# The last layer's two attentions as one pipeline of 16 batches, its normalization folded into weights and a factor per token

## The edit

One attention call handles 16 batches: batches 0 to 7 use the weights of attention 2, batches 8 to 15 those of attention 3 (`layer_of`). The norm between them is gone. Its shift goes into a bias: the projection of ln1_b by the unscaled weights is computed in the fold phase and added to q and k in their eviction, and to the output before the last projection for v. Its scale ln1_w is multiplied into the weights. Its division by the standard deviation becomes a factor per token, which is worked out in the fold phase from the variance that is already there, and applied where q, k and v leave PSUM; for that the evictions of these batches are cut in two, one for each tile of 128 tokens. The mean of xn is taken as zero. xT is read by both halves as the first norm left it. The ring, the counts and the loop bounds go by the 16 batches.

```diff
-        def ring_order():
+        def ring_order(batches):
             order = [("T", 0, 0), ("T", 0, 1)] + [("S1", 0, p) for p in range(LEAD)]
-            for b in range(BATCH):
+            for b in range(batches):
                 for k in range(PAIRS):
                     order.append(("S2", b, k))
                     b1, p1 = divmod(PAIRS * b + k + LEAD, PAIRS)
-                    if b1 < BATCH:
...
+                    if b1 < batches:
                         order.append(("S1", b1, p1))
-                    if k in (1, 5) and b + 1 < BATCH:
+                    if k in (1, 5) and b + 1 < batches:
                         order.append(("T", b + 1, k // 4))
             return order
 
         LEAD = 5
-        RING = ring_order()
-        RING_AT = {use: i for i, use in enumerate(RING)}
-
-        def slot_of(kind, b, i):
-            return 2 * (RING_AT[kind, b, i] % 3)
+        RING = {n: ring_order(n) for n in (BATCH, 2 * BATCH)}
+        RING_AT = {n: {use: i for i, use in enumerate(RING[n])} for n in RING}
+
+        def batches_of(a):
+
+            return 2 * BATCH if a == 2 else BATCH
+
+        def slot_of(a, kind, b, i):
+            return 2 * (RING_AT[batches_of(a)][kind, b, i] % 3)
...
+        bv3 = sb("bv3", [P, 1])
+        lg2 = sb("lg2", [P, TILES, 16])
...
-            dict(w=col(region_b, PACK3, "wqkv2"), bias=None, bv=None,
+            dict(w=col(region_b, PACK3, "wqkv2"), bias=lg2.rearrange("p a b -> p (a b)"), bv=bv3[:, :],
...
+        def layer_of(a, b):
+
+            return ATT[a + b // BATCH], b % BATCH
...
         def project_dve(dve, a, b):
-            A = ATT[a]
+            A, own_b = layer_of(a, b)
             if b > 1:
                 z_done(dve, a, b - 2)
             dve.wait_ge(proj_done, 8 * a + b + 1)
             dst = qkf[:, b % 2, :].rearrange("p (w s c) -> p w s c", w=2, s=2)
             src = bank7[:, :].rearrange("p (s w c) -> p w s c", w=2, s=2)
-            if A["bias"] is None:
+            if A is ATT[3]:
+                bias = A["bias"].rearrange("p (w c) -> p w c", w=2)
+                for t in range(TPB):
+                    n = 2 * own_b + t
+                    ins = nc.vector.scalar_tensor_tensor(out=dst[:, :, t, :], in0=src[:, :, t, :], scalar=rs[:, n:n + 1],
+                                                         in1=bias, op0=ALU.mult, op1=ALU.add)
+                ins.then_inc(qk_evac, 1)
+            elif A["bias"] is None:
                 nc.vector.tensor_copy(dst, src).then_inc(qk_evac, 1)
...
+            if A is ATT[3]:
+                for t in range(TPB):
+                    at = 2 * own_b + t
+                    ins = nc.scalar.activation(Vaug[:, b % 2, t, :].rearrange("p (h c) -> p h c", c=32)[:, :, 0:HD],
+                                               bank[:, t * P:(t + 1) * P].rearrange("p (h c) -> p h c", c=HD),
+                                               ACT.Copy, scale=rs[:, at:at + 1])
+                ins.then_inc(v_evac, 1)
+                return
...
+            nc.tensor.matmul(bank7[:, 0:2 * P], R("ln1b").to_broadcast([P, P]), R("wqkv2")[:, 0:2 * P], start=True,
+                             stop=True)
+            nc.tensor.matmul(bank7[:, 2 * P:2 * P + 1], R("wqkv2")[:, 2 * P:3 * P], R("ln1b"), start=True,
                              stop=True).then_inc(pe_out, 1)
...
+        def second_scale_dve(dve, own, c, eps):
+
+            g = nc.vector
+
+            def step(ins):
+                own.inc(ins)
+                own.wait(dve)
+
+            step(g.tensor_tensor(nt[:, :], rs[:, :], rs[:, :], ALU.mult))
+            step(g.tensor_tensor(nt[:, :], nt[:, :], mv[:, :, 1], ALU.mult))
+            g.tensor_scalar(ve[:, :], nt[:, :], eps, None, ALU.add).then_inc(dve_out, 1)
+            dve.wait_ge(act_out, c["act_out"] + 1)
+            step(g.reciprocal(rs[:, :], sd[:, :]))
+            step(g.tensor_tensor(nt[:, :], ve[:, :], rs[:, :], ALU.mult))
+            step(g.tensor_tensor(nt[:, :], nt[:, :], rs[:, :], ALU.mult))
+            step(g.tensor_scalar(nt[:, :], nt[:, :], -0.5, 1.5, ALU.mult, ALU.add))
+            step(g.tensor_tensor(rs[:, :], rs[:, :], nt[:, :], ALU.mult))
+            c["dve_out"] += 1
+            c["act_out"] += 1
+
+        def fold_act(act, c):
+
+            act.wait_ge(dve_out, c["dve_out"] + 1)
+            nc.scalar.activation(sd[:, :], ve[:, :], ACT.Sqrt).then_inc(act_out, 1)
+            c["dve_out"] += 1
+            c["act_out"] += 1
+            c["pe_out"] += 1
+
+        def fold_dve(dve, own, c):
+            second_scale_dve(dve, own, c, 1e-5)
             dve.wait_ge(pe_out, c["pe_out"] + 1)
+            nc.vector.tensor_copy(lg2[:, :, :].rearrange("p a b -> p (a b)"), bank7[:, 0:2 * P])
+            nc.vector.tensor_copy(bv3[:, :], bank7[:, 2 * P:2 * P + 1])
+            nc.vector.tensor_scalar(col(region_b, PACK3, "wqkv2"), col(region_b, PACK3, "wqkv2"),
+                                    col(region_b, PACK3, "ln1w"), None, ALU.mult)
             nc.vector.tensor_copy(r3[:, 0:256], bank6[:, 0:256])
             nc.vector.tensor_copy(r3[:, 384:640], bank6[:, 256:512])
             nc.vector.tensor_copy(r3[:, 256:384], col(region_b, PACK3, "wv"))
...
-            ("norm", xn, y, False, 1e-5, (w3("ln1w"), w3("ln1b"))), ("attention", 3),
             ("norm", z, y, False, 1e-5, (w3("ln2w"), w3("ln2b"))), ("route", 2), ("sorted", 2),
```

More of the change, by code:

```diff
@@ L265, in build @@
         lg = sb("lg", [P, TILES, 16])
-        lg2 = sb("lg2", [P, TILES, 16])
         cand = sb("cand", [P, TILES, 16])
@@ L407, in head_rows @@
             return slice(SLOT * h, SLOT * h + SLOT)
+        def layer_of(a, b):
+            return ATT[a + b // BATCH], b % BATCH
         def project_qk_pe(pe, a, b):
+            A, own_b = layer_of(a, b)
             for t in range(TPB):
-                ins = nc.tensor.matmul(bank7[:, t * SEQ:(t + 1) * SEQ], xT[:, (2 * b + t) * P:(2 * b + t + 1) * P],
-                                       ATT[a]["w"][:, 0:2 * P], start=True, stop=True)
+                at = (2 * own_b + t) * P
+                ins = nc.tensor.matmul(bank7[:, t * SEQ:(t + 1) * SEQ], xT[:, at:at + P], A["w"][:, 0:2 * P],
+                                       start=True, stop=True)
             ins.then_inc(proj_done, 1)
         def project_v_pe(pe, a, b, bank):
+            A, own_b = layer_of(a, b)
             for t in range(TPB):
-                ins = nc.tensor.matmul(bank[:, t * P:(t + 1) * P], xT[:, (2 * b + t) * P:(2 * b + t + 1) * P],
-                                       ATT[a]["w"][:, 2 * P:3 * P], start=True, stop=True)
+                at = (2 * own_b + t) * P
+                ins = nc.tensor.matmul(bank[:, t * P:(t + 1) * P], xT[:, at:at + P], A["w"][:, 2 * P:3 * P],
+                                       start=True, stop=True)
             ins.then_inc(vproj_done, 1)
         def project_dve(dve, a, b):
-            A = ATT[a]
+            A, own_b = layer_of(a, b)
             if b > 1:
@@ L488, in attention_pool @@
                 bo = ATT[a]["bo"].unsqueeze(1).to_broadcast([P, 2, P])
-            for b in range(1, BATCH):
+            for b in range(1, batches_of(a)):
                 pool.wait_ge(qk_evac, 8 * a + b + 1)
@@ L493, in attention_pool @@
                     split(nc.gpsimd, pool, own, b, w, z_ready, res[:, w, :])
-                if ATT[a]["bo"] is not None:
+                if layer_of(a, b)[0]["bo"] is not None:
                     for c in ((0, 1) if b == 1 else (b,)):
@@ L511, in slot_free @@
             def slot_free(kind, b, i):
-                at = RING_AT[kind, b, i]
+                at = RING_AT[batches_of(a)][kind, b, i]
                 if at < 3:
                     return
-                was, b0, i0 = RING[at - 3]
+                was, b0, i0 = RING[batches_of(a)][at - 3]
                 if was == "T":
@@ L526, in T @@
                 slot_free("T", b, h)
-                s = slot_of("T", b, h)
+                s = slot_of(a, "T", b, h)
                 if h == 0:
@@ L542, in S1 @@
                 slot_free("S1", b, p)
-                s = slot_of("S1", b, p)
+                s = slot_of(a, "S1", b, p)
                 if p % 4 == 0:
@@ L578, in S2 @@
                 slot_free("S2", b, p)
-                s = slot_of("S2", b, p)
+                s = slot_of(a, "S2", b, p)
                 pe.wait_ge(q2_evac, 4 * B + p // 2 + 1)
@@ L637, in project_out @@
                 for t in range(TPB):
-                    ins = nc.tensor.matmul(bank6[:, t * P:(t + 1) * P], onT[:, t * P:(t + 1) * P], A["wo"],
+                    ins = nc.tensor.matmul(bank6[:, t * P:(t + 1) * P], onT[:, t * P:(t + 1) * P], layer_of(a, b)[0]["wo"],
                                            start=True, stop=True)
@@ L645, in scores @@
                 b1, p1 = divmod(PAIRS * b + k + LEAD, PAIRS)
-                if b1 < BATCH:
+                if b1 < batches_of(a):
                     S1(b1, p1)
@@ L659, in attention_pe @@
             S1(0, 4)
```

(52 more changed lines are left out.)

## The program it belongs to

```python
def _layernorm(x, w, b):
    m = jnp.mean(x, axis=-1, keepdims=True)
    v = jnp.mean(jnp.square(x - m), axis=-1, keepdims=True)
    return (x - m) * jax.lax.rsqrt(v + EPS) * w + b          # EPS = 1e-5
...
def _L3_ffn_ref(x, ...):
    x = x + _msa(_layernorm(x, ln1_w, ln1_b), w_qkv, w_proj)     # 16 heads of 8
    x = x + _moe_mlp(_layernorm(x, ln2_w, ln2_b), gate_w, gate_b, w1, w2)
    return x
...
xn = _layernorm(x, axis=-1)
x = x + _L3_attn_ref(xn, w_qkv, b_qkv, w_fc, b_fc) + _L3_ffn_ref(xn, ...)
```

## Where the time went without the edit

| | before |
|---|---|
| time, median of 3 runs | 1235.2 us (1235.03 to 1236.74) |
| the profiled execution, its time and its span | 1235.42 us, 1233.6 us |
| PE, DVE, ACT, POOL busy over the span | 74%, 62%, 49%, 33% |
| 1020 to 1040 us (attention 3): PE, DVE, ACT busy, granted clock | 19.53, 18.17, 16.37 us, 1.00 |
| 940 to 960 us (drain, norm, start): PE, DVE, ACT busy, granted clock | 9.12, 12.22, 7.08 us, 0.66 |
| 960 to 980 us (start of attention 3): PE, DVE, ACT busy, granted clock | 12.27, 15.49, 8.68 us, 0.66 |

### One profiled run, no edit

One profiled execution on the slowest core, in us unless ns is written; L12 is line 12 of the kernel. 1 busy time (PEld: TensorE's weight loads), 2 busy tenths in 40 slices (PEclk: granted clock), 3 DMA queues, 4 the chain that ended last, 5 costly groups with the idle time before them and its releaser, 6 DMA issues. The chain is left out here.

```text
span 1233.6 us, 25962 instructions
## 1 busy us (share of the span) xinstructions
PE 914.4 (74%) x9190; PEld 670.9 (54%) x9190; DVE 758.8 (62%) x1807; ACT 603.5 (49%) x989; POOL 409.6 (33%) x625
## 2 busy tenths in 40 slices
PE   2499997824999989902698698589996699963590
PEld 2356656713666659901477577455653466532590
DVE  4589983456777644414646545579985799954250
ACT  1178884412566663301143445268885488861130
POOL 1446521342655605563001000144420433302424
PEclk9589998955999998955799899779998799995795
DMA  9000001240000002224000000000000000000122
GB/s 359 28 14 15 10 2 52 80 169 0 21 15 23 18 2 77 81 53 181 0 1 1 1 1 0 0 1 2 2 2 1 2 2 2 2 1 15 57 60 71
DMA packets 39043, 43.84 MB, mean 36 GB/s; under 512 B 5152, under 2 KB 35616, under 8 KB 38432
## 3 DMA queue, kind: packets, MB, share of 16 engines
q1 hardware_dynamic: 21744, 28.14, 6.5%
q0 software_dynamic: 4096, 8.40, 2.3%
q10 hardware_dynamic: 13104, 5.97, 1.7%
HBM read 28.73 MB, written 13.76 MB: 34 GB/s over the span
## 5 line engine op out<-in xcount | busy, mean ns | idle before, releaser
L842 ACT ACTIVATE work<-ring 128x1024 f32<-128x1024 f32 (+1 forms) x256 | 249.1, 973 | 80.4 <-PE ring L584 50.0
L738 DVE TENSOR_REDUCE mrow<-ring 128x4 f32<-128x1024 f32 x192 | 233.5, 1218 | 34.9 <-PE ring L552 34.9
L612 PE MATMUL bank<-work,Vaug 128*32 128x256 f32 (+1 forms) x2048 | 132.1, 371 | 1.9 <-DVE work L759 1.5
L458 POOL CAST Z<-work 128x512 bf16<-128x512 f32 (+1 forms) x120 | 79.8, 665 | 160.4 <-DVE work L433 86.7
L386 PE MATMUL ring<-common,xn 128*128 128x128 f32 x64 | 14.3, 415 | 105.4 <-DVE xn L326 105.4
L534 PE MATMUL ring<-identb,Z 128*128 128x128 bf16 x1024 | 76.4, 235 | 18.7 <-DVE Z L455 18.4
L831 ACT ACTIVATE work<-bank 128x512 bf16<-128x512 bf16 x128 | 76.4, 597 | 15.1 <-PE bank L571 14.7
L534 PEld LDWEIGHTS ring<-identb,Z 128*128 128x128 bf16 x1024 | 66.2, 106 | 30.6 <-DVE Z L455 20.6
L612 PEld LDWEIGHTS bank<-work,Vaug 128*32 128x32 f32 x2048 | 64.2, 109 | 32.2 <-issue 3.6
L386 PEld LDWEIGHTS ring<-common,xn 128*128 128x128 f32 x64 | 12.8, 220 | 106.1 <-issue 105.9
L461 POOL MEMSET Z<- 128x64 bf16 x28 | 4.9, 175 | 182.4 <-PE bank L571 182.4
(11 more groups left out here) (314 smaller groups left out, 2156.7 us busy)
## 6 DMA issues: line engine op xcount, KB each, us to landing
work<-sorted_in SPq DMA_DIRECT2D x91, 64.0 KB, 1.9
sorted_out<-work ACTq DMA_DIRECT2D x91, 64.0 KB, 1.6
region_b<-in_pack SPq DMA_DIRECT2D x1, 4747.5 KB, 13.9
region_a<-in_pack SPq DMA_DIRECT2D x1, 4242.0 KB, 14.0
region_a<-in_pack SPq DMA_DIRECT2D x1, 3598.0 KB, 14.1
region_b<-in_pack SPq DMA_DIRECT2D x1, 3332.5 KB, 22.4
sorted_in<-z SPq DMA_DIRECT2D x2, 1024.0 KB, 18.3
out<-x SPq DMA_DIRECT2D x1, 1024.0 KB, 6.2
```

The source lines that it names most:

```text
L458: return g.tensor_copy(dst, src.unsqueeze(2).to_broadcast([P, R, count, HD]))
L612: ins = nc.tensor.matmul(bank6[32 * j:32 * j + 32, g * SEQ + from_q:(g + 1) * SEQ], Vaug[:, b % 2, t, 32 * head:32 * head + 32], PT[:, PT_ ...
L738: g.tensor_reduce(mrow[:, p, :], ring[:, s:s + 2, :].rearrange("p h (t n) -> p (h t) n", t=2), AX_X, ALU.max).then_inc(red_done, 1)
L842: g.activation(PT[:, PT_SLOT[p], :].rearrange("p (h n) -> p h n", h=2)[:, :, 0:width], ring[:, s:s + 2, 0:width], ACT.Exp, scale=SC).then_ ...
```

## Measured

Change in run time: -2.4%.

| | before | after |
|---|---|---|
| median | 1235.97 us (4 runs) | 1206.81 us (1204.94 to 1210.25, 4 runs) |
| profiled execution, its span | 1235.42 us, 1233.6 us | 1204.94 us, 1203.2 us |
| PE, DVE, ACT, POOL busy over the span | 74%, 62%, 49%, 33% | 75%, 62%, 50%, 34% |
| last V eviction of attention 2, of attention 3 | 924.03, 1085.47 us | 923.87, 1053.58 us |

The ratio of the times is 0.9762, with a 95% interval of 0.9744 to 0.978: the kernel is faster by 27 to 32 us. The median of before comes out 0.8 us above the one it was predicted from; the ratio leaves out the slowest of its four runs, 1260.57 us, as it is 2% above the others.

A forecast was written before the change was run, and what follows sets the result against it. The prediction took the batch period, 15.52 us with TensorE busy 19.53 of 20 us, to bound the kernel inside the attentions. Sum: 1235.2 - 37.3 + 2.3 + 1.5 = 1201.7 us, 8 times in 10 between 1197.5 and 1206.5.

The forecast's parts named there:

- the gap between the attentions: Between the last layer's two attentions: nothing is full while two batches drain, the norm runs alone and the second pipeline fills.
- the time per batch: Inside both attentions: one V eviction every 15.52 us, so the same two batches lie eight periods, 124.2 us, apart when merged.
- 37.3 us given back: Between the two attentions' last V evictions: 161.5 us apart before, 124.2 us in one pipeline, all of the saving on the path.
- left the first attention as it was: End of batch 15 and all behind it: claimed to stay as they are, with the first attention's last V eviction at 924.03 us.
- The fold stage: Ahead of the attentions: one more float32 projection, a column matmul, a PSUM copy, a scaling and small VectorE steps; 2.3 us added.
- The chain for the factor per token: In the fold stage: a chain of small VectorE steps, with most of the added work claimed hidden under TensorE.
- The evictions cut in two: Second layer's batches: about 0.2 us more each on VectorE and ScalarE per batch; 1.5 us for eight batches.
- the two multiply-adds: Per batch of the second layer, on eviction: two multiply-adds of 0.44 us replace one copy of 0.69 us.
- an even chance that it shows: Second layer's evictions: VectorE and ScalarE have a little room, so the extra shows "as likely as not".
- The strongest way to slower: Merged attention: granted clock doesn't last through 250 us of unbroken work; five slow batches give 1241 us; held unlikely, slower 0.02.
- price of a batch at the lower level: At the lower clock: score matmuls take 0.61 in place of 0.39 us, so a batch takes some 7.8 us more.

## Looking back

### Why the prediction was wrong

Predicted were 1201.7 us (1197.5 to 1206.5), measured 1206.81 us. Direction and mechanism held: the gain is the gap between the attentions. One term was mis-sized, the time per batch, and with it the time lies 0.3 us above the range.

**What the change gave, and the main cause.** The kernel got faster by 27 to 32 us because the second attention's batches now follow the first's in a full pipeline. A V eviction is the copy of a batch's projected V out of PSUM, once per batch. The last V evictions of the two attentions were 161.44 us apart and are 129.71 us apart, 31.7 us less. With the normalization folded but the two attentions still run one after the other, the distance was 150.90 us: the norm phase was 10.5 us of the gain (11.9 us at the boundary, less 1.4 us in the second attention, whose evictions are cut in two), and draining one pipeline and filling the next 21.2 us, two thirds. With TensorE kept busy by matmuls that nobody reads in the gap of the kernel before, the distance fell by 3.7 us, so at least that much of the gap was the lower granted clock (0.66 from 940 to 980 us).

**The period of a batch (the step that failed).** The prediction took 15.52 us as the time per batch, from two neighbouring V evictions at 908.51 and 924.03 us, and so eight periods as 124.2 us and 37.3 us given back. Those two were the last of the first attention. All periods of a full pipeline were 16.12 us in the kernel before; only the last of each pipeline is 15.52 us, as no batch comes two behind whose q and k would be projected. With the projections of q and k left out of the merged kernel all periods of the full pipeline were 15.5 us (15.52 to 15.58); with GpSimd's splits of q and k left out they stayed at 16.12 and 16.31 us. Between the two last V evictions of the merged kernel that short period occurs once in the eight, not eight times: 7 x 16.12 + 15.52 = 128.4 us, so 33.1 us are given back, 4.2 us less than predicted. The prediction also left the first attention as it was, but its last period becomes a full one, 0.6 us more. Together they are 4.8 of the 5.1 us that the prediction was off.

**The fold stage.** Put at 2.3 us, measured 1.77 us (4.95 against 3.18 us). The chain for the factor per token was hidden under TensorE, as predicted.

**The evictions cut in two.** Put at 1.5 us for eight batches, measured 1.5 us: with whole evictions and no factor per token the distance was 128.37 in place of 129.71 us, 1.3 us less, and the period ahead of it 16.11 in place of 16.31 us. The prediction had the two multiply-adds at 0.44 us each; together they took 0.87 us, where the copy or addition took 0.69 us. An estimate from the Trainium skill ("VectorE: DVE Perf Modes", the section on the TRN2 errata: 120 cycles and one per element from PSUM, at 0.96 GHz) would be 0.78 us for two of 256 elements and 0.66 us for one of 512; the trace has more for both, and decides. That the sum came out was partly luck: the prediction gave both VectorE and ScalarE about 0.2 us per batch and an even chance that it shows. VectorE's 0.18 us showed in every period, since TensorE waited for that eviction, and ScalarE's longer V eviction (0.63 for 0.38 us) cost nothing, since nothing waited for it.

**The clock.** The strongest way to slower was that the full clock wouldn't last through 250 us of unbroken work. It did: 1.00 in every stretch of 20 us from 820 to 1060 us. The prediction's price of a batch at the lower level, 7.8 us, doesn't follow from the score matmuls that it cites: 0.61 in place of 0.39 us would be some 8.7 us on 15.52, an estimate that no run tests.

**The sum again.** 1235.2 - 33.1 + 0.6 + 1.8 + 1.5 = 1206.0 us, between the profiled execution (1204.94 us) and the median (1206.81 us). What is left lies within what executions of the same kernel differ by: the four of the kernel after ranged over 5.3 us, and in the two traces stretches of unchanged work differed by 2.1 us ahead of the change and by 1.3 us behind it. The range predicted left 4.8 us on that side, and didn't allow for both a mis-sized term and this spread.

### What to carry to other kernels

To price the joining of two software pipelines, measure from the same event of the last item of one to that of the other, and take off the number of items times the period; read that period over several items in the middle, since the last ones lack the work that is done ahead for later items and look cheap. Two loops over independent or nearly independent data can be worth joining even where the work between them is small: draining and filling cost more here (21.2 us) than the phase between them (10.5 us). What an engine at 91% busy does need not all count: its steps held up by GpSimd were slack, while 0.18 us more of an eviction that TensorE waited for went into every period.

### What the runs showed of the hardware

- VectorE's 8-element tensor_tensor took 194 to 201 ns with GpSimd's splits left out (GpSimd busy 4.63 and 1.22 of 80 us) and up to 712 ns beside GpSimd's splits, 384 ns in the median. Taking that away freed 3.7 of 80 us of VectorE and no time of the pipeline.
- Keeping TensorE busy held the granted clock at 1.00 through the norm phase and the first projections (1.13 in place of 2.08 us), but the clock fell again while the pipeline filled (0.83 from 960 to 980 us, four score matmuls 0.61 in place of 0.39 us), with TensorE busy 14.20 of 20 us there and idle for 1.54 and 1.34 us shortly before the first slow score matmul.
- In one execution (that of the merged kernel without most projections) TensorE had a granted clock of 0.50, its lower level, from 600 to 640 us while it was busy 20.00 of each 20 us; in the execution of the merged kernel the same code had 0.98 and 0.91, though the stretch from 580 to 600 us was alike in both (0.67, busy 7.00 of 20 us). Why the clock didn't rise there stays open; it is no effect of what that kernel leaves out, which comes later.
